# Reciprocal roots of a graph-attention loop: moved from GpSimd to VectorE, with edges and gathers laid out anew

**Profiler page.** How to read it: one execution, slowest core, us unless ns; L and a number is a source line. 1 busy time by engine, 2 the same in 40 slices (tenths; PEclk the granted TensorE clock), 3 DMA queues, 4 the chain that set the end, 5 groups by cost and what they waited for, 6 DMA issues and landing times.

```text
span 291.4 us, 4141 instructions
## 1 busy us (share of the span) xinstructions
PE 225.6 (77%) x1316; PEld 177.6 (61%) x1319; DVE 213.0 (73%) x619; ACT 165.8 (57%) x286; POOL 183.6 (63%) x203
## 2 busy tenths in 40 slices
PE   7498988931124867899889888997799899597990
PEld 7344433300012555898779778996589898496980
DVE  2535999799843885696887869899979988797111
ACT  2589999800003467866866798686376534453320
POOL 8581536860047768787877867878856687046542
PEclk9789999995555799999999999999979999999996
DMA  5999999999975536655555645555662455112110
GB/s 153 359 399 415 414 413 413 407 394 327 353 244 166 161 102 184 188 160 164 159 164 166 175 128 159 134 169 171 185 173 79 112 146 146 34 38 72 44 64 27
DMA packets 23457, 58.03 MB, mean 199 GB/s; under 512 B 4019, under 2 KB 12485, under 8 KB 21382
## 3 DMA queue, kind: packets, MB, share of 16 engines
q0 software_dynamic: 8368, 27.01, 32.4%
q1 hardware_dynamic: 14228, 29.91, 27.2%
q10 hardware_dynamic: 834, 0.79, 1.1%
HBM read 51.40 MB, written 10.49 MB: 212 GB/s over the span
## 4 chain that ended last, share of the span: by engine, by line
POOL 26%; DVE 19%; PE 17%; DMA 12%; ACT 12%; issue 11%; SPq 1%; POOLq 0%; ACTq 0%; DVEq 0%
POOL arena L761 16%; ACT arena L1210 6%; DMA tab_scratch<-in_x_dram 6%; PE bank L1014 6%; POOL tab L751 4%; PE score L1005 4%; DVE arena L1699 4%; POOL rstd_late L781 4%; DMA tab<-in_x_dram 3%; DVE arena L1705 3%; DMA arena<-kv_scratch,places 3%; ACT tab L1193 2%; PE bank L869 2%; ACT arena L1201 2%; DVE logits L1660 2%
## 5 line engine op out<-in xcount | busy, mean ns | idle before, releaser
L761 POOL DMA_INDIRECT arena<-kv_scratch,places x79 | 87.6, 1109 | 22.2 <-issue 22.2
L1005 PE MATMUL score<-h_t,w_sb 128*128 128x128 f32 x512 | 62.3, 275 | 0.0
L1014 PE MATMUL bank<-w_sb,gelu_t 128*128 128x256 f32 x256 | 61.9, 386 | 0.0
L1005 PEld LDWEIGHTS score<-h_t,w_sb 128*128 128x128 f32 x512 | 60.0, 192 | 0.6 <-ACT h_t L1329 0.3
L1014 PEld LDWEIGHTS bank<-w_sb,gelu_t 128*128 128x128 f32 x256 | 48.1, 195 | 5.9
L1275 ACT ACTIVATE gelu_t<-score 128x512 f32<-128x512 f32 x32 | 19.1, 597 | 26.6 <-PE score L1005 26.4
L781 POOL TENSOR_TENSOR rstd_late<-var_late,minus_half 128x1 f32<-128x1 f32 (+3 forms) x23 | 20.7, 899 | 20.9 <-DVE var_late L1768 20.6
L751 POOL DMA_INDIRECT tab<-tab_scratch,places x16 | 17.8, 1111 | 22.5 <-DVE place_value L1628 18.1
L869 PE MATMUL bank<-tab,arena 128*128 128x512 f32 x64 | 30.6, 628 | 1.4 <-ACT arena L1201 1.0
L1658 DVE TENSOR_TENSOR arena<-arena,query 128x1024 f32<-128x1024 f32 (+3 forms) x22 | 24.5, 1113 | 4.3 <-DMA arena<-kv_scratch,places 2.4
L1660 DVE TENSOR_REDUCE logits<-arena 128x32 f32<-128x1024 f32 (+3 forms) x22 | 24.4, 1111 | 0.8
(11 more groups left out here) (148 smaller groups left out, 422.0 us busy)
## 6 DMA issues: line engine op xcount, KB each, us to landing
arena<-in_adj_dram SPq DMA_DIRECT2D x6, 1024.0 KB, 12.1
w_sb<-in_adj_dram SPq DMA_DIRECT2D x6, 1024.0 KB, 13.4
kv_scratch<-arena SPq DMA_DIRECT2D x8, 512.0 KB, 10.2
tab<-in_x_dram SPq DMA_DIRECT2D x4, 512.0 KB, 11.5
own_t<-in_adj_dram SPq DMA_DIRECT2D x2, 1024.0 KB, 11.8
gelu_t<-in_adj_dram SPq DMA_DIRECT2D x2, 1024.0 KB, 10.9
tab_scratch<-in_L_gnn_h_target_dram SPq DMA_DIRECT2D x1, 2048.0 KB, 14.0
tab_scratch<-in_x_dram SPq DMA_DIRECT2D x1, 2048.0 KB, 17.8
```

The source lines that it names most:

```text
L761: pool.indirect_dma_start(kv_ring[:, ring_at[m] + j, :], None, kv_dram[:, :], at).then_inc(gathered[m][piece], 16)
L1005: mm = pe.matmul(hid_ps[(2 * n + half) % 3][:, f % 4 * P:(f % 4 + 1) * P], w1_sb[:, k, f * P:(f + 1) * P], h2_t[:, n % 2, k, :], start=(k ...
L1014: pe.matmul(ff_ps[:, 0:D], gelu_t[:, n % 2, f, :], w2_sb[:, f, :], start=(f == 0), stop=False, skip_group_check=True)
```

**Old kernel.**

| | us |
|---|---|
| median of 3 executions | 293.27 |
| profiled execution, device time | 293.14 |
| its span in the trace | 291.4 |
| TensorE (PE) busy | 225.6 |
| VectorE (DVE) busy | 213.0 |
| GpSimd (POOL) busy | 183.6 |
| ScalarE (ACT) busy | 165.8 |

**Task.**

```python
def _L0_gnn_ref(h_source, h_target, edge_mask, source_mask, target_mask, ...):
    hs = layer_norm(h_source, ln1_scale, ln1_bias)
    ht = layer_norm(h_target, ln1_scale, ln1_bias)
    ...
    q = (ht @ Wq + bq).reshape(T, H, HD) / jnp.sqrt(jnp.float32(HD))
    k = (hs @ Wk + bk).reshape(S, H, HD)
    v = (hs @ Wv + bv).reshape(S, H, HD)
    logits = jnp.einsum('thd,shd->hts', q, k)
    logits = jnp.where(edge_mask[None] != 0, logits, NEG)
    probs = jax.nn.softmax(logits, axis=-1)
    ctx = jnp.einsum('hts,shd->thd', probs, v).reshape(T, D)
    attn = ctx @ Wo + bo
    ...
    ht = ht + attn
    ht = layer_norm(ht, ln2_scale, ln2_bias)
    ...
    ff = jax.nn.gelu(ht @ W1) @ W2
    return ht + ff
x = _layernorm(x + _L0_gnn_ref(x, L0_gnn_h_target, adj, nodemask, nodemask, ...), axis=-1)
```

**Modification.** For loop steps 0 to 6 the root of the step's group is taken by VectorE with the function newton (a first guess by integer arithmetic and three Newton steps: 10 small instructions, each waiting for the one before), called in make_shift; GpSimd's rsqrt_group is left out there. The six groups of the lead and steps 7 to 16 keep pow on GpSimd. The tables that say in which step a tile's own row is used (OWN_STEP), where own rows stand among the gathers (OWN_AT), which gathers stand in which step (ROWS_BY) and which K and V pieces VectorE does where (STEP_EDGES) are all new. The numbers of gathers and pieces are the same.

```diff
@@ -72,33 +72,35 @@
     PIECE = 5
 
 
-    OWN_STEP = [-5, -4, -3, -2, -1, 0, 1, 1, 2, 3, 4, 4, 5, 6, 7, 8]
-
-
-    OWN_AT = [0, 0, 3, 4, 10, 13, 18, 20, 29, 31, 39]
-    ROWS_BY = [(6, 12), (12, 16), (20, 23), (27, 30), (33, 37), (39, 45), (46, 50), (54, 58), (62, 67), (67, 71), (72, 76), (78, 81), (81, 81), (81, 81), (81, 81), (81, 81), (81, 81)]
+    OWN_STEP = [-5, -4, -3, -2, -1, 0, 1, 1, 2, 2, 3, 4, 5, 6, 7, 8]
+
+
+    OWN_AT = [0, 1, 4, 4, 7, 7, 19, 22, 29, 33, 48]
+    ROWS_BY = [(6, 18), (19, 19), (23, 30), (34, 34), (40, 40), (43, 53), (53, 58), (62, 65), (65, 65), (67, 73), (73, 76), (78, 81), (81, 81), (81, 81), (81, 81), (81, 81), (81, 81)]
 
 
 
     STEP_EDGES = [
-        ("V2 K3", "", "K4"),
-        ("", "V3", "K5 V4"),
-        ("V5", "", "K6"),
-        ("V6", "K7", "V7"),
-        ("", "K8", "V8"),
+        ("K3", "", "V2 K4 V3"),
+        ("", "", "K5 V4"),
+        ("", "V5", "K6"),
+        ("V6", "", "K7 K8 V7"),
+        ("", "", "V8"),
         ("K9", "", "K10 V9"),
-        ("", "", "K11 K12a"),
-        ("V10", "K12b", "K13a V11"),
-        ("V12a", "V12b", "K13b"),
-        ("V13a", "K14a", "K14b"),
-        ("V13b", "K15a", "V14a"),
-        ("K15b", "", "V14b"),
-        ("K15c", "K15d", "V15a V15b"),
-        ("", "V15c", "V15d"),
+        ("", "", "K11 V10 K12a"),
+        ("", "K12b", "V11 V12a K13a"),
+        ("", "V12b", "K13b"),
+        ("K14a", "V13a", "V13b K14b K15a"),
+        ("", "", "K15b"),
+        ("V14a", "", "V14b K15c"),
+        ("", "K15d", "V15a V15b V15c"),
+        ("", "", "V15d"),
         ("", "", ""),
         ("", "", ""),
         ("", "", ""),
     ]
+
+    ROOTS_ON_DVE = [(0, 0), (0, 1), (0, 2), (0, 3), (0, 4), (0, 5), (0, 6)]
     RING = 52
     RING_BEGIN = 16
     KV_SLOTS = TILES
@@ -518,7 +520,7 @@
 
         def on_pool(key):
 
-            return key[0] != "own"
+            return key[0] != "own" and key not in ROOTS_ON_DVE
 
         def powers_until(key):
             return sum(group_at[other] <= group_at[key] for other in group_at if on_pool(other))
@@ -795,7 +797,8 @@
                 if lo == 0:
                     for m, j in lead_fetches:
                         if m == ROOT:
-                            rsqrt_group(("lead", j))
+                            if on_pool(("lead", j)):
+                                rsqrt_group(("lead", j))
                         else:
                             fetch(m, j)
                 saved, drained = lo, False
```

**After the run.** Change in run time: +0.57%.

The changed kernel takes 295.09 us (median of 40 executions), the kernel before 294.18 us (40 executions). The ratio is 1.0057, 95% interval 1.0039 to 1.0076: slower by 0.6%, some 1.7 us by the ratio (the two medians differ by 0.9 us), where I had forecast 290.8 us.

The account below looks back on a forecast made before the run. Three engines run close, with GpSimd's gathers and pows on the chain and nearly full VectorE setting the end. VectorE's 14.7 - 9.0 - 5 - 1.3, about -0.6 us, and 2 us for layout took 293.3 to 290.8 us, range 286 to 296.5.

Parts of the forecast that it names:

- GpSimd gains 0.8 us for each root that it leaves out: GpSimd's gather stream: leaving out a pow saves about 0.8 us a step, 5.5 us in seven steps.
- the last gathers can then land 6 us earlier: End of GpSimd's gather stream: without seven pows and stops for variances, the last gathers land some 6 us earlier.
- The chain was to add 14.7 us to VectorE: VectorE, seven steps: ten dependent small instructions a step, 0.21 us apart, add 2.1 us each, 14.7 us in all.
- The 9.0 us of waits for roots: VectorE: its waits for GpSimd's roots go, taking away 9.0 us.
- 5 us as slack that a fuller VectorE swallows: VectorE's other waits, among them attention product 3.4 us and a query 1.2 us: partly swallowed, counted as 5 us.
- The three terms: VectorE: 14.7 us of chains added, 9.0 us of root waits and 5 us of other waits taken away.
- The wait for the last gather, 1.27 us: VectorE: its wait for the last gather goes as well, 1.27 us, entered as 1.3 in the sum.
- the last term: New layout: third V piece of tile 15 a step earlier and GpSimd kept from stopping, taken as another 2 us gained.
- The sum of -2.6 us: Whole kernel: about -0.6 us on VectorE and 2 us for the new layout, together some 2.5 us of 293.3.
- The rival that I had held strongest, 299 us: VectorE's other waits stay at TensorE's pace; tile 15's pieces end 5.7 us later; slower by over 1% had chance 0.21.

**Why the prediction was wrong.**

The main cause: VectorE's stream of instructions, and not GpSimd's gathers, paces the loop up to step 7, and the Newton chains put on it about as much as the waits that went. The seven chains take 14.1 us; the waits fell by 14.7 us, from 15.0 to 0.3 us, and pieces that were moved into the stretch took up the rest. Cutting each chain to its first instruction, with nothing else changed, took the changed kernel from 295.09 to 291.14 us, and the kernel with the old layout from 300.18 to 289.61 us. Moving the roots alone, with the old layout, cost 7 us (ratio 1.0182); with that layout a nearly free root would have given 1.5%. Some 1.2 us more are paid outside the span of the trace: device time is longer than the span by 1.7 us before and by 3.0 us after, and by 1.7 us again when the Newton steps are left out. The median span is 291.5 and 292.05 us before (two groups of executions) and 292.1 us after, so inside the trace the change is worth next to nothing. I had no term for the part outside.

The stretches show that nearly all is decided ahead of step 7's shift. A step's shift is the small VectorE instruction that needs the root, and from step 7 on GpSimd takes the roots again in all kernels. Tile 15's context is the last large sum on VectorE. In us (starts from the timelines, the last column to the end of the span):

| kernel | first gather to step 7's shift | to tile 15's context | to the end |
|---|---|---|---|
| before | 115.07 | 68.79 | 24.61 |
| old layout, roots on VectorE | 123.14 | 67.52 | 24.01 |
| old layout, first guess alone | 113.38 | 67.53 | 24.09 |
| after | 116.67 | 67.89 | 24.31 |
| after, first guess alone | 114.33 | 67.86 | 24.23 |
| after, gathers of steps 8 to 11 earlier | 116.50 | 67.11 | 24.48 |
| after, first guess alone, step 7's root ahead of four gathers | 111.75 | 69.56 | 24.34 |
| after, values of tile 2 and step 7's root earlier | 116.64 | 67.82 | 24.02 |

The last two columns move by 2.5 us at most, the first by 11.4 us. In it the changed kernel lost 1.6 us, and it won 1.2 us behind it (0.9 and 0.3).

Point by point:

- That GpSimd gains 0.8 us for each root that it leaves out fits: it was eight gathers further on at step 7 (62 rows issued ahead of the root instead of 54, in 1.2 us more; a gather takes 1.25 us with its gap). Seven roots are 5.5 us of that; the rest was not taken apart. That the last gathers can then land 6 us earlier was wrong: they stand behind roots for which GpSimd waits for VectorE, 26.0 us in all instead of 19.0, and the last one started only 0.3 us earlier. Nor would it have paid: with those gathers put ahead, the last one started 12.5 us earlier and the kernel took 295.84 us.
- The chain was to add 14.7 us to VectorE: 14.1 us measured. The 9.0 us of waits for roots went. Of the other waits I had counted 5 us as slack that a fuller VectorE swallows; 5.7 us went (6.0 us before, 0.3 us after), but not for that reason. With the old layout VectorE had as much to do from 113 us to that shift (79.9 us busy, 80.0 us in the changed kernel) and kept 8.0 us of waits. It is the new layout that fills them. The three terms make +0.7 us with my sizes, and -0.6 us with the measured ones, and the trace has +1.2 us at step 7's shift. The 1.8 us between are about the size of one piece that the new layout moved: the values of tile 2 stood ahead of step 0's statistics, where VectorE now waits 3.12 us for a gather, and stand now behind step 0's root, 1.7 us in a stretch without waits. It would have been there to see in the diff. But put back, together with step 7's root ahead of four gathers, it gained nothing measurable (294.85 us): waits of 2.3 us came up instead.
- The wait for the last gather, 1.27 us, was to go: it shrank to 0.88 us.
- The step that failed is the last term: 2 us for the new layout, for a piece of tile 15 a step earlier and a GpSimd that does not stop, which was read from no row. What the layout is worth was already in the 5 us of swallowed waits, so this counted it a second time; what it did beside that was to make the stretch up to step 7's shift some 1.8 us longer than the terms above give. The third V piece (weighed values) of tile 15 did move a step forward, but VectorE does the same pieces in the same time, and only their order among the steps changed: VectorE begins the last keys 0.6 us earlier and tile 15's context 0.3 us later. From step 7's shift to the end of the span the changed kernel needs 92.2 us, the old layout with the same roots 91.5 us. And a GpSimd that does not stop is worth nothing where nobody waits for it. The sum of -2.6 us had 2 us of that term and 1.3 us of the last gather in it, where some 0.4 us could be shown.
- The rival that I had held strongest, 299 us, in which the waits that are not for roots all stay, was near for another kernel: the roots alone in the old layout took 300.18 us. The waits for TensorE stayed there, and grew (6.4 us, 3.4 us before; the granted clock was 0.83 in that trace from 115 to 125 us, where before has 1.00, so part may not be the change). What the new layout does is to fill them: from 1.0182 to 1.0057 it brings back 1.25%, some 3.7 us, out of the 1.8% that the roots cost. It does not reach what it set out from.

The floor beneath is shared. In the changed kernel GpSimd, too, issues with hardly a stop up to step 7 (from 105 to 200 us it waits 1.6 us for variances and 0.9 us for an output row), and its root of step 7 is done within 0.1 us of VectorE's work. So with the chain cut to one instruction 12.4 us less on VectorE gave only 4.0 us, as 9.5 us of waits for TensorE's products, ScalarE's exp and one root came up. That root put ahead of four gathers gave 2.2 us more (288.89 us). TensorE was busy 74 to 75 of the 85 us from 115 to 200 us in the kernels before and after, and 80.2 us in this last one.

What stays open: the exact share of the moved pieces in the 1.6 us that the stretch to step 7 is longer, since undoing one of them changed only the kind of waits; and why the Newton steps make the part of the device time outside the span 1.2 us longer.

**What to carry to other kernels.**

An engine's wait is not idle time to be filled for free: the work put in it must be shorter than the wait. Here a hand-over that cost VectorE 9.0 us in seven steps was replaced by chains of 14.1 us, and only other waits could pay the rest. Before moving small work off an engine that leads the chain of waits, ask who consumes what it will deliver earlier. Here that engine only waited longer at its next meeting point, and one run with the deliveries put earlier by hand (12.5 us earlier, no gain) shows it before any layout is tuned. A term for "a better order" that no row carries should be zero in the sum. And subtract the span from the device time, before and after: a part of a small change can lie outside the trace (here 1.2 us).

**What the hardware showed beside that.**

- Ten dependent VectorE instructions on 128x2 to 128x4 elements start 0.197 us apart (1.97 us from the first to the shift behind them), each 0.16 us long, and two columns or four make no difference (1.96 to 2.00 us for the three chains of 2 or 4 columns in the changed kernel, 1.97 to 2.18 us for the four of 3 columns, where the longest has a first instruction of 0.36 us).
- One pow on GpSimd of the same shape (128x2) took 0.71 us in one step and 1.63 us in another of the kernel before, and a gather's 0.95 us became 1.4 us or more (up to 2.3 us) in 9 to 19 of the 95 gathers of every trace. The hand-over of a root with GpSimd free took 1.0 us on VectorE's side (steps 5 and 6 of before): less than the 1.97 us of the chain.
- Device time beyond the span is 1.67 to 1.86 us in every execution, of those with the span on record, without the Newton steps, and 2.49 to 3.49 us in all but two (1.92 and 2.06 us) with them.
- GpSimd stands 8.9 us at the drain between the last gathers and the first stores of the end, before and after. The chain that ended last does not pass through it.
